# Three passes of rounded halves for the last four channel tiles of the out projection, with logits made from the centred rows

### Which function is being tuned?

```python
mod = (silu(c) @ wmod)                      # sa, ca, ga, sb, cb, gb, 1024 each
ga = (2 * (ga >= 0) - 1) * maximum(abs(ga), 0.25)      # gb likewise
h = layernorm(x) * (1 + ca) + sa
# attention stand-in: in projection, conv, silu, selective scan with 16 states
y = (ys + D * xc) * silu(z)                 # 2048 channels
x = x + ga * (y @ out_proj_w.T)             # the out projection: 2048 -> 1024
h = layernorm(x) * (1 + cb) + sb
# feed-forward stand-in on h: 24 logits of the rms-normed row
xn = h * rsqrt(mean(h * h) + eps)
logits = xn @ [W_res, W_pre, W_post].T + bases     # then 50 Sinkhorn turns, softmax
x = x + gb * ffn(h)
```

### Which lines change?

Tiles 12 to 15 of the out projection are computed as high x high, high x low and low x high of operands in the rounded float type. ScalarE makes the high half of the weights, GpSimd the low one; ScalarE rounds the gated values and VectorE makes their rest. The weights of tiles 12 and 13 are loaded apart from the ring. ScalarE writes |ga| and its sign when it copies the modulation out of PSUM, and VectorE makes the floor in one operation after the last gate. The mean comes from sums taken while `x1` is written, the variance from a Square on ScalarE. TensorE turns the centred and scaled row before its standard deviation is known; the logits are multiplied by it afterwards, and the logits of the shift are added. The products that filled the time between the two token tiles are replaced by the shift's logits.

```diff
+SIDE_OUT = (12, 13)
+SIDE_STEPS = (55, 58)
 SSM_AFTER = {4: (), 5: (0,), 6: (1, 2), 7: (3, 4), 8: (5, 6), **{kt: (kt - 2,) for kt in range(9, KD)}}
-FLOOR_STEPS = (54, 56, 58, 60, 62)
...
+                if step == (NG - 1) * N + 2:
+                    sp.wait_ge(s["gate_read"], GK * MT * (NG - 2))
+                    for i, kt in enumerate(SIDE_OUT):
+                        if i:
+                            sp.wait_ge(s["side_in"], 16 * i)
+                        sp.dma_start(side_w[i], w_out[kt]).then_inc(s["side_in"], 16)
...
+            def shift_columns():
+                pe.wait_ge(s["da_ready"], GK * STEPS)
+                pe.wait_ge(s["scan_done"], GK * STEPS)
+                for k in range(KH):
+                    mm = pe.matmul(sb_ps[0][:, k:k + 1], rows[0:1, 1, k * P:(k + 1) * P], corner[0:1, 0:1], start=True, stop=True)
+                mm.then_inc(s["sb_mm"], 1)
...
+            def shift_logits():
+                pe.wait_ge(s["sb_ev"], 1)
+                pe.wait_ge(s["ffn_in"], 16 * 2)
+                for k in range(KH):
+                    mm = pe.matmul(sb_ps[1], sb_cols[:, k:k + 1].to_broadcast([P, P]), wlg[:, k, :], start=(k == 0), stop=(k == KH - 1))
+                mm.then_inc(s["sb_mm"], 1)
             def project_out(kt, tiles, halves=(0, 1)):
                 pe.wait_ge(*w_slot_in("out", kt))
...
                     pe.wait_ge(s["gate_done"], MT * (kt // GK) + tt + 1)
                     for half in halves:
                         mm = pe.matmul(ps[2 * tt + half][:], z_sb[:, kt, tt * P:(tt + 1) * P],
-                                       w_slot("out", kt)[:, half * 512:(half + 1) * 512], start=(kt == 0), stop=(kt == KD - 1))
-                        if kt == KD - 1:
-                            mm.then_inc(s["out_mm"], 1)
+                                       w_slot("out", kt)[:, half * 512:(half + 1) * 512], start=(kt == 0), stop=False)
                 if MT - 1 in tiles and kt < KD - GK:
                     mm.then_inc(s["out_used"], 1)
...
                 for kt, tt in out_units(step):
                     project_out(kt, [tt])
             turn_last_y()
+            last = range(KD - GK, KD)
             for tt in range(MT):
                 project_out(KD - GK - 1, [tt])
+            for tt in range(MT):
+                pe.wait_ge(s["z_high"], tt + 1)
                 for half in range(2):
-                    for kt in range(KD - GK, KD):
-                        project_out(kt, [tt], [half])
+                    halves = slice(half * 512, (half + 1) * 512)
+                    for kt in last:
+                        if tt == 0 and half == 0:
+                            pe.wait_ge(s["wo_split"], kt - last[0] + 1)
+                        for w in out_parts(kt):
+                            pe.matmul(ps[2 * tt + half][:], z_parts[0][:, kt - last[0], tt * P:(tt + 1) * P], w[:, halves],
+                                      start=False, stop=False)
+                    if half == 0:
+                        pe.wait_ge(s["z_low"], tt + 1)
+                    for kt in last:
+                        mm = pe.matmul(ps[2 * tt + half][:], z_parts[1][:, kt - last[0], tt * P:(tt + 1) * P],
+                                       out_parts(kt)[0][:, halves], start=False, stop=(kt == last[-1]))
+                    mm.then_inc(s["out_mm"], 1)
             def keep_warm(bank, count):
...
                     pe.matmul(ps[bank][:, 0:C], corner[:], mod_parts[:, 0, 0:C], start=True, stop=True)
             pe.wait_ge(s["ffn_in"], 16 * 3)
+            shift_columns()
             for tt in range(MT):
                 if tt:
-                    keep_warm(0, WARM[0])
-                pe.wait_ge(s["h2_done"], tt + 1)
+                    shift_logits()
                 for j in range(2):
+                    pe.wait_ge(s["t_done"], 2 * tt + j + 1)
                     bank = 4 + j
                     if tt == 0 and j == 0:
                         pe.wait_ge(s["gate_read"], MT * KD)
...
                         mm = pe.transpose(ps[bank][:, k * P:(k + 1) * P], h2[:, tt, (4 * j + k) * P:(4 * j + k + 1) * P], idn[:])
                     mm.then_inc(s["h2_turned"], 1)
                 for k in range(KH):
...
             def copy_mod(m):
                 act.wait_ge(s["sum_mm"], m + 1)
+                if m < 2:
+                    half = slice(m * 512, (m + 1) * 512)
+                    if m == 0:
+                        act.wait_ge(s["gate_read"], GK * MT)
+                    act.activation(rows[:, 0, half], ps[MOD_BANKS[m]][:], ACT.Abs)
+                    own.link(act.activation(ga_sign[:, half], ps[MOD_BANKS[m]][:], ACT.Sign))
+                    act.activation(ga_sign[:, half], ga_sign[:, half], ACT.Sign, scale=2.0, bias=1.0).then_inc(s["mod_ev"], 1)
+                    return
                 act.activation(rows[:, m // 2, (m % 2) * 512:(m % 2 + 1) * 512], ps[MOD_BANKS[m]][:], ACT.Identity,
                                bias=1.0 if m // 2 == 2 else 0.0).then_inc(s["mod_ev"], 1)
+            def high_out_w(kt):
+                act.wait_ge(*out_w_in(kt))
+                if kt == SIDE_OUT[0]:
+                    act.wait_ge(s["gate_read"], GK * MT * (NG - 1))
+                act.activation(out_parts(kt)[0], out_w(kt), ACT.Copy).then_inc(s["wo_high"], 1)
...
+                if step in SIDE_STEPS:
+                    high_out_w(SIDE_OUT[SIDE_STEPS.index(step)])
+            for kt in range(SIDE_OUT[-1] + 1, KD):
+                high_out_w(kt)
+            for tt in range(MT):
+                act.wait_ge(s["gate_done"], MT * (NG - 1) + tt + 1)
+                act.activation(z_parts[0][:, :, tt * P:(tt + 1) * P], zgroup(NG - 1)[:, :, tt * P:(tt + 1) * P], ACT.Copy
+                               ).then_inc(s["z_high"], 1)
             act.preload_act_table_set("natural_log_exp_and_others")
             for tt in range(MT):
+                act.wait_ge(s["mean_ready"], tt + 1)
+                if tt:
+                    act.wait_ge(s["ssq2_done"], 2 * tt)
+                act.activation(sq_out, x1[:, tt], ACT.Square, bias=mv[:, tt, 0:1], accum_out=mv[:, tt, 1:2]).then_inc(s["ssq2_done"], 1)
+                if tt:
+                    act.wait_ge(s["sb_mm"], 2)
+                    act.activation(w_sb, sb_ps[1], ACT.Copy).then_inc(s["sb_ev"], 1)
+                act.wait_ge(s["h2_turned"], 2 * tt + 1)
+                act.activation(h2T[:, 0:4, tt * P:(tt + 1) * P], ps[4][:].rearrange("p (k c) -> p k c", c=P), ACT.Copy).then_inc(s["h2_ev"], 1)
                 act.wait_ge(s["var2_ready"], tt + 1)
                 own.link(act.activation(sm[:, 1, tt:tt + 1], sm[:, 0, tt:tt + 1], ACT.Ln))
                 act.activation(sm[:, 1, tt:tt + 1], sm[:, 1, tt:tt + 1], ACT.Exp, scale=-0.5).then_inc(s["rstd2_ready"], 1)
+                if tt == 0:
+                    act.wait_ge(s["sb_mm"], 1)
+                    act.activation(sb_cols, sb_ps[0], ACT.Copy).then_inc(s["sb_ev"], 1)
                 act.wait_ge(s["h2_done"], tt + 1)
-                if tt:
-                    act.wait_ge(s["ssq2_done"], tt)
+                act.wait_ge(s["ssq2_done"], 2 * tt + 1)
                 act.activation(sq_out, h2[:, tt], ACT.Square, accum_out=Lall[:, tt, NL:NL + 1]).then_inc(s["ssq2_done"], 1)
-                for j in range(2):
-                    act.wait_ge(s["h2_turned"], 2 * tt + j + 1)
-                    act.activation(h2T[:, 4 * j:4 * j + 4, tt * P:(tt + 1) * P], ps[4 + j][:].rearrange("p (k c) -> p k c", c=P), ACT.Copy
...
+            def low_out_w(kt):
+                pool.wait_ge(s["wo_high"], kt - (KD - GK) + 1)
+                high, low = out_parts(kt)
+                pool.tensor_tensor(low, out_w(kt), high.bitcast(F32), ALU.subtract).then_inc(s["wo_split"], 1)
             def floor_row(r, sign, part, done):
                 g = rows[:, r]
                 if part == 0:
                     pool.wait_ge(s["mod_ev"], 2 * r + 2)
-                    pool.wait_ge(s["gate_read"], GK * MT)
+                    pool.wait_ge(s["v_ready"], GK // 2 * STEPS)
                     own.mark(pool.tensor_scalar(sign, g, 0.0, 2.0, ALU.is_ge, ALU.mult))
                     return
                 pool.wait_ge(s["pool_own"], own.n)
...
             for step in range(STEPS):
                 g, n = divmod(step, N)
-                if step in FLOOR_STEPS:
-                    floor_row(0, signs[0], FLOOR_STEPS.index(step), "ga_ready")
                 if step:
                     pool.wait_ge(*b_slot_in(step))
                 else:
...
                         pool.wait_ge(s["scan_done"], i - VR + 2)
                     b = bbc[:, step % BR].rearrange("p (o t) -> p o t", o=1).to_broadcast([P, 2, T])
                     pool.tensor_tensor(vy[:, i % VR:i % VR + 2], u_sb[:, kt % UR:kt % UR + 2], b, ALU.mult).then_inc(s["v_ready"], 1)
-
+                if step - 1 in SIDE_STEPS:
+                    low_out_w(SIDE_OUT[SIDE_STEPS.index(step - 1)])
```

(91 more changed lines are left out.)

1 line of the change is left out of this document (removed).

### What does the profiler show before the change?

The page is one execution under the profiler, slowest core; times in us unless marked ns, Lnnn a source line. Parts: engine busy times, 40 slices in busy tenths (PEclk is TensorE's granted clock), DMA queues, the critical chain, the costliest instruction groups (busy, mean ns, idle before and its releaser), DMA issues. The chain is left out here.

```text
span 617.3 us, 6641 instructions; the slowest of 8 cores (610.0 to 617.3 us)
## 1 busy us (share of the span) xinstructions
PE 476.0 (77%) x1934; PEld 297.3 (48%) x1934; DVE 506.7 (82%) x1129; ACT 344.2 (56%) x566; POOL 407.1 (66%) x179
## 2 busy tenths in 40 slices
PE   2489999999799797997799896787668999440026
PEld 0267777775466455554555553334334444340015
DVE  4689764342989698998898999999987998599997
ACT  2313322226789889889789798798653431330003
POOL 0546633102999787897799897999999990097000
PEclk9999999997799798999799998999988999775559
DMA  7999432202422222246345776456124430000001
GB/s 204 327 312 280 145 104 70 68 1 53 153 86 99 72 87 69 86 126 209 142 130 190 218 263 172 169 176 185 36 51 129 148 133 0 1 2 1 1 1 69
DMA packets 25384, 73.50 MB, mean 119 GB/s; under 512 B 4019, under 2 KB 4659, under 8 KB 24260
## 3 DMA queue, kind: packets, MB, share of 16 engines
q1 hardware_dynamic: 25348, 73.07, 37.8%
HBM read 71.98 MB, written 1.08 MB: 118 GB/s over the span
## 5 line engine op out<-in xcount | busy, mean ns | idle before, releaser
L956 POOL TENSOR_TENSOR vy<-u_sb,bbc 128x1024 f32<-128x1024 f32 x128 | 301.3, 2385 | 66.5 <-DVE u_sb L1083 38.3
L1093 DVE TENSOR_TENSOR_SCAN hring<-bank_pair,vy 128x512 f32<-128x512 f32 x256 | 292.5, 1202 | 22.3 <-issue 9.1
L797 ACT ACTIVATE bank_pair<-dt_sb,alog 128x512 f32<-128x512 f32 x256 | 176.3, 689 | 59.2 <-DVE hring L1093 57.5
L514 PE MATMUL bank<-tmp,idn 128*128 128x512 f32 x220 | 109.5, 622 | 2.9 <-DVE zth L1110 2.2
L500 PE MATMUL bank<-idn,hring 128*128 128x128 f32 x512 | 73.9, 291 | 47.2 <-DVE hring L1093 47.1
L407 PE MATMUL bank<-hT_part,w_parts 128*128 128x512 f32 x384 | 97.9, 409 | 6.4 <-POOL hT_part L915 5.3
L500 PEld LDWEIGHTS bank<-idn,hring 128*128 128x128 f32 x512 | 60.9, 148 | 83.7 <-DVE hring L1093 78.0
L407 PEld LDWEIGHTS bank<-hT_part,w_parts 128*128 128x128 f32 x384 | 72.4, 191 | 29.1 <-POOL hT_part L915 7.3
L773 ACT ACTIVATE tmp<-bank,ccm 128x512 f32<-128x512 f32 x110 | 74.2, 675 | 4.4 <-PE bank L500 4.4
L908 POOL TENSOR_TENSOR w_parts<-wring,w_parts 128x1024 fp32r<-128x1024 f32 x16 | 38.6, 2420 | 50.0 <-DVE w_parts L1027 28.7
L583 PE MATMUL bank<-wring,z_sb 128*128 128x512 f32 x128 | 59.3, 611 | 2.7 <-DMA wring<-in_w_out 2.7
(11 more groups left out here) (156 smaller groups left out, 514.0 us busy)
## 6 DMA issues: line engine op xcount, KB each, us to landing
wring<-in_w_in SPq DMA_DIRECT2D x32, 512.0 KB, 4.7
wring<-in_w_mod SPq DMA_DIRECT2D x32, 512.0 KB, 6.3
bbc<-b_rows SPq DMA_DIRECT2D x63, 256.0 KB, 3.8
dt_sb<-in_w_mod_cols SPq DMA_DIRECT2D x8, 1024.0 KB, 16.1
wring<-in_w_out SPq DMA_DIRECT2D x16, 512.0 KB, 4.8
vy<-in_x SPq DMA_DIRECT2D x4, 512.0 KB, 7.5
u_sb<-in_x SPq DMA_DIRECT2D x1, 1024.0 KB, 11.7
z_sb<-in_x_proj SPq DMA_DIRECT2D x1, 768.0 KB, 16.6
```

What stands on the lines that cost most here:

```text
L514: pe.matmul(ps[2 + tt][:], idn[:], weighed(step, tt), start=(n == 0), stop=(n == N - 1 or step == PE_SUMS - 1)).then_inc(s["acc_done"], 1)
L797: act.activation(ps[6 + i % 2][:], dt_sb[:, kt, :], ACT.Exp, scale=alog[:, kt, n:n + 1]).then_inc(s["da_ready"], 1)
L956: pool.tensor_tensor(vy[:, i % VR:i % VR + 2], u_sb[:, kt % UR:kt % UR + 2], b, ALU.mult).then_inc(s["v_ready"], 1)
L1093: dve.tensor_tensor_scan(hring[:, i % HR], ps[6 + i % 2][:], vslot(i), 0.0, ALU.mult, ALU.add).then_inc(s["scan_done"], 1)
```

### How long did it take before?

| what | value |
|---|---|
| time, median of 3 runs | 615.87 us (615.24 to 622.23) |
| time of the profiled execution | 619.03 us |
| its span, slowest core | 617.3 us (cores 610.0 to 617.3) |
| TensorE busy | 476.0 us, 77% |
| VectorE busy | 506.7 us, 82% |
| ScalarE busy | 344.2 us, 56% |
| GpSimd busy | 407.1 us, 66% |
| scans, line 1093 | 292.5 us, 256 of them |
| float32 products of the out projection, line 583 | 59.3 us, 128 pieces (two for each product) |

### What happened to the run time?

New time over old: 1.0079, so slower.

The changed kernel takes 622.2 us (median of 9 runs) against 616.1 us of the kernel before on the same chip: ratio 1.0079 with a 95% interval of 1.0054 to 1.0104. Three of its nine runs were slowed by a die at a lower granted clock; the six others have a median of 619.7 us, and every ratio here compares only such undisturbed runs. It is slower by 0.8% (the medians 619.7 and 616.1 alone would give 0.6%, near the lower end of the interval). The profiled execution took 622.2 us, with a span of 620.4 us (before 617.3 us).

What follows compares the result with a forecast made beforehand. It took VectorE, GpSimd close behind, as the bound up to the scans' end and TensorE behind them. 2.7 us off, 1.5 and 1.7 on made about half a microsecond slower: 616.2 us, range 611.5 to 620.0.

Steps and rivals of the forecast that it cites:

- The floor of `ga` off GpSimd gives back 2.7 us.: In the scans: a scan sat idle 2.72 us for GpSimd's floor operation; taking that floor off GpSimd gives back 2.7 us.
- The weight splits and the sign forms on ScalarE: Up to the scans' end: two ScalarE copies (1.06 us) in gaps between decays, plus earlier sign work, cost an estimated 1.5 us.
- Three rounded passes let TensorE end the products about 1.5 us sooner.: Behind the scans: 13.9 us of products become 48 single ones, 12.3 us; TensorE ends about 1.5 us sooner, minus a wait.
- VectorE's new fixed order costs 1.7 us in spite of that.: Behind the scans: VectorE normalizes tile 0 before taking tile 1, waiting for transposes until about 523; ends 1.7 us later.
- The Square of `h2` ended last: Behind the scans: the Square (1.06 us and a read) ends last, 1.2 us after h2, ahead of the next operation.
- The rival: GpSimd's floor of `gb` holds VectorE, about 620 us.: In the tail: the later floor holds VectorE (2.78 us instead of 0.69), twice or more; about 620 us; no separate chance given.

### Why was the prediction right or wrong?

It forecast 616.2 us, within 0.1% of the kernel before (its own sum, +0.5 on 615.87 us, makes 616.4); the changed kernel is slower by 0.8% (ratio 1.0079, 1.0054 to 1.0104), and its 622.2 us lie above the stated range of 611.5 to 620.0. By the ratio it would be 620.7 us, only just above. That it would move by less than 2% held; the size of the loss and its main place did not.

**The main cause.** When ScalarE copies `ga`, the gate of the first residual, out of PSUM it now runs three operations a half, |ga| and two sign operations (0.60, 0.59 and 0.63 us), where one copy of 0.60 us stood. They stand in steps 24 and 28 of the scans, between decays, at a place where ScalarE has next to no idle time: the next decay started 1.65 us after the first of them instead of 0.50 us, and steps 24 to 31 took 49.3 us instead of 46.0. With the kernel changed in all but this (ScalarE's single copy back, |ga| and its sign left out) these steps took 46.4 us and the ratio, measured in another session against the kernel before beside it, was 0.9991 instead of 1.0079.

**Step by step.**

- *The floor of `ga` off GpSimd gives back 2.7 us.* Right in its mechanism, low in its size: steps 52 to 63 fell from 72.5 to 68.4 us, by 4.1. The forecast counted one wait of 2.72 us that it had read; there were five parts of the floor. The kernel before with only the new floor shows the same (68.3 us).
- *The weight splits and the sign forms on ScalarE put "an estimated 1.5 us back".* This is the step that failed. The weight splits cost nothing: without them steps 52 to 63, where their two copies of 1.04 us and GpSimd's remainders lie, took 68.3 us against 68.4. The sign forms alone cost 2.9 to 3.3 us in steps 24 to 31 (49.3 us with them, 46.4 with them left out, 46.0 before). The forecast named "ScalarE work earlier" without reading the steps in which it lands. Four extra operations of about 0.6 us are 2.4 us, and the two steps in which they stand grew by 2.3 us; a third step, in which a copy of ScalarE now waited 1.27 us for TensorE, grew by another 1.0.
- *Three rounded passes let TensorE end the products about 1.5 us sooner.* Right in direction, low in size. The block from the last plain tile to the end of the products went from 17.33 to 14.45 us, by 2.9. With plain products in the changed kernel the stage from the last scan to the logits took 35.6 us instead of 32.8, so 2.8 us. The estimate used the pace of the in projection (0.257 us a pass), the passes here followed each other at 0.227 us. With the old order of work behind the scans put back, though (statistics, `h2` and turns as before), the passes brought no gain: 33.1 us, against 29.9 with plain products.
- *VectorE's new fixed order costs 1.7 us in spite of that.* Right in mechanism, and near in size by luck in part: the stage from the last scan to the logits went from 30.5 to 32.8 us, 2.3 longer, but with plain products the new order alone costs 5.7 us (35.6 against 29.9), and the passes take 2.8 off. Both are well above what was forecast and the errors offset. VectorE stood idle 4.70 us for the turned halves of tile 0, while the products of tile 1 were finished. With `x1` of tile 1 taken first the stage took 31.2 us; on top of the kernel without sign forms that edit brought the ratio from 0.9991 to 0.9954. The Square of `h2` ended last, as forecast: the next operation waited 0.18 us for it. On the way to it the turns of tile 1 took 1.97 us at half the clock instead of 1.09, about 0.9 us that the forecast did not have.
- *The rival: GpSimd's floor of `gb` holds VectorE, about 620 us.* The holding is there (2.28 us instead of 0.69), but it cost the changed kernel nothing: without that floor the stage still took 32.8 us, as the held operations end ahead of the 4.70 us wait. With the old order behind the scans it did cost 2.2 us (33.1 against 30.9, one execution each). The rival named a time near the measured one by a cause that wasn't acting.

The forecast added 1.5 and 1.7 and took off 2.7. With the measured terms the sum is +3.3 + 2.3 - 4.1 = +1.5 us: the ScalarE term was low by 1.8, the order by 0.6, the gain by 1.4. That sum holds for a middle core and would give 617.4 us, inside the range; the ratio stands for 4.9 us. The other 3.4 us, which the forecast put at nothing, lie, as far as the spans show it (2.1 to 2.5 us by the medians here), in how far the slowest core falls behind the middle one. With the changed kernel this lag was 2.9 to 8.6 us in the six executions that the comparison counts, median 5.6; with only the new floor 1.0 to 7.4, median 2.6 of seven; with the sign forms left out 1.3 to 6.3, median 3.7 of ten. The kernel before had medians of 3.5 us (15 executions) and 3.1 us (18) in the sessions of the experiments. The largest lags (8.6 and 7.2 us) come from two cores of a die at a clock of 0.88. A theory that the change itself brings this about fell: the kernel before shows such pairs too, in five of 15 executions of one session (clock 0.885 to 0.894, the slowest core 7 to 9 us late) and in none of 18 of the other, in which the kernel without sign forms ran. So the larger lag of the changed kernel may be chance, and this stays open. It also bounds what is shown of the main cause: the sign forms' share is 2.9 to 3.3 us by the stages, about 0.5%, and the rest of the 0.9% by which the ratio fell without them is not shown to be theirs. In that session the middle core without sign forms was 1.5 us under that of the kernel before, as its stages say (-1.3). The kernel with the old order behind the scans has a ratio of only 1.0009 (up to 1.0061) at a stage sum of +1.9 us.

### What carries over to other kernels?

Work that is taken off a loaded engine lands somewhere: look up the very steps in which the new operations will be issued and whether their engine has idle time there, and price an operation on a full engine at its whole length at least, one in a gap at nothing. A share of busy time over the span (here 56% for ScalarE) doesn't tell the two apart. And when products are made shorter, see that the next engine's order of work still lets it take them, and that its own operations are not held by work that the change has moved later: an engine's order is fixed, so a wait for one tile's turns holds back the finished products of the next.

### What did the runs show of the hardware that was not expected?

**VectorE held by GpSimd depends on where the operands lie.** Beside GpSimd's operations on SBUF, VectorE's operations with both tensors in SBUF took 2.28 us instead of 0.69 and, with the old order, 3.06 us instead of 1.28. That hold came beside GpSimd's operations on two tensors; beside its operation on one (from 504.61, 3.10 us) the same sum of line 1281 took 0.80 us in the changed kernel and 0.69 us in the one with the old order. The product that reads PSUM (line 1280) took its 0.69 us at 502.08 on core 3 while GpSimd ran its own from 502.13. The Trainium skill, "SBUF — State Buffer", section "Who interferes with whom", says that only the port pair shared by VectorE and GpSimd contends, as an exclusive lock. The trace agrees for the operations on two tensors and for the product out of PSUM. Beside the operation on one tensor, which lies in SBUF as well, it does not: the sum was not held.

**A lower clock on two cores of a die.** Windows view of core 0 after:

```profile
460.00:500.00 40.00, 38.90 (x116) 20.26 (x116) 36.30 (x38) 18.93 (x27) 30.95 (x15) 0.81 0.48 124
```

and core 3 of the same die in the same execution:

```profile
460.00:500.00 40.00, 36.60 (x128) 18.96 (x127) 38.92 (x49) 19.21 (x27) 32.77 (x15) 1.00 0.42 109
```

Cores 0 and 1 were granted 0.81 and took 37.0 us from the last scan to the logits, cores 2 to 7 32.7 to 32.9. The Trainium skill, "TensorE: Matmul & The Clock Gate", Part 1, tells of a peak-current limiter that takes the whole die to 13/16 (0.81) once three of its cores run dense matmuls. The level agrees; that it takes the whole die doesn't hold here, where a pair of cores had it and the other pair had 1.00. What chooses the pair was not tried.

**Half the clock where less was expected.** In the changed kernel the granted clock of core 3 stood at 0.50 from 515 to 530 us, 1.2 GHz; before it was 0.89 there. No idle time of TensorE preceded it: from 510 to 515 us TensorE was busy for 4.75 us at the full clock, with the shift's columns (1x1), the turns and the logits of tile 0, and the shift's logits that began at 514.76 already took 3.25 us where the same number of pieces had taken 1.97. The eight turns took 1.97 us instead of 1.09 and the logits of a tile 3.58 instead of 1.97. The changed kernel with plain products did the same on all eight cores, and the kernel before with only the new floor kept 1.09 us for these turns on all eight, so the new order brings it without the passes. The filling products that the change removed stood just there. But in the kernel with the old order, which has them, and without the `gb` floor, turns behind an idle time of 2.24 us still took 1.69 us and logits 3.61 us, so beside the passes the filling as it stood did not suffice to keep the clock.
